# Making the gates chunk by chunk inside the first expert's pass

**Trace summary.** The page is one execution under the profiler, slowest core; times in us unless marked ns, Lnnn a source line. Parts: engine busy times, 40 slices in busy tenths (PEclk is TensorE's granted clock), DMA queues, the critical chain, the costliest instruction groups (busy, mean ns, idle before and its releaser), DMA issues. The chain is left out here.

```text
span 3685.0 us, 58925 instructions
## 1 busy us (share of the span) xinstructions
PE 3384.3 (92%) x19952; PEld 2973.1 (81%) x19952; DVE 2225.2 (60%) x4656; ACT 1086.9 (29%) x2467; POOL 501.1 (14%) x295
## 2 busy tenths in 40 slices
PE   8789898989896999959899878999999999999999
PEld 8688888888885888848888866888888888888887
DVE  7455555555554544446666676666666666666665
ACT  2233333333333222223333322222222222222222
POOL 2222222222210000021212220010101010000000
PEclk9889999999998999979999988999999999999999
DMA  1222222222211000045565520000000000000000
GB/s 29 46 32 41 38 41 38 41 38 41 38 27 51 1 1 0 1 120 135 132 144 128 130 73 35 0 23 0 23 0 23 0 23 0 23 1 22 0 19 26
DMA packets 83261, 145.88 MB, mean 40 GB/s; under 512 B 8336, under 2 KB 62717, under 8 KB 81439
## 3 DMA queue, kind: packets, MB, share of 16 engines
q1 hardware_dynamic: 83134, 144.08, 17.8%
HBM read 102.21 MB, written 41.84 MB: 39 GB/s over the span
## 5 line engine op out<-in xcount | busy, mean ns | idle before, releaser
L1790 PE MATMUL gm_down<-gm_w,gm_hh 128*125 128x512 f32 x2048 | 721.9, 394 | 5.3 <-DVE gm_hl L68 5.3
L1752 ACT ACTIVATE gm_hid<-gm_up,gm_b 128x500 f32<-128x500 f32 x512 | 347.5, 679 | 990.1 <-PE gm_up L1781 937.0
L1791 PE MATMUL gm_down<-gm_w,gm_hl 128*125 128x256 f32 x2048 | 575.0, 281 | 0.0
L1790 PEld LDWEIGHTS gm_down<-gm_w,gm_hh 128*125 128x125 f32 x2048 | 379.4, 185 | 103.3 <-DVE gm_hl L68 9.8
L1781 PE MATMUL gm_up<-gm_xh,gm_w1h 128*128 x1024 | 403.1, 394 | 14.0 <-ACT gm_hid L1752 12.3
L1781 PE MATMUL gm_up<-gm_xl,gm_w1h 128*128 x1024 | 401.3, 392 | 0.0
L1781 PE MATMUL gm_up<-gm_xh,gm_w1l 128*128 x1024 | 399.3, 390 | 0.0
L683 PE MATMUL at_score<-at_relx,at_qrow 128*128 128x112 f32 (+5 forms) x2048 | 395.7, 318 | 0.0
L1791 PEld LDWEIGHTS gm_down<-gm_w,gm_hl 128*125 128x125 f32 x2048 | 380.5, 186 | 2.9
L68 DVE TENSOR_TENSOR gm_hl<-gm_hid,gm_hh 128x500 fp32r<-128x500 f32 x512 | 347.8, 679 | 17.5
L580 ACT ACTIVATE at_prob<-at_score,at_nmax 128x112 f32<-128x112 f32 (+5 forms) x512 | 198.0, 392 | 519.9 <-DVE at_nmax L520 510.3
(11 more groups left out here) (259 smaller groups left out, 6430.2 us busy)
## 6 DMA issues: line engine op xcount, KB each, us to landing
at_qrep<-q_rows SPq DMA_DIRECT2D x256, 128.0 KB, 4.5
fe_stk<-z_pieces SPq DMA_DIRECT2D x16, 2048.0 KB, 16.2
gm_raw<-in_gm_w SPq DMA_DIRECT2D x16, 1024.0 KB, 5.0
z_pieces<-fe_zh SPq DMA_DIRECT2D x32, 256.0 KB
z_pieces<-fe_lin SPq DMA_DIRECT2D x32, 256.0 KB
z_pieces<-fe_sqh SPq DMA_DIRECT2D x32, 256.0 KB
z_pieces<-fe_sq SPq DMA_DIRECT2D x32, 256.0 KB
fe_stk<-z_pieces SPq DMA_DIRECT2D x16, 512.0 KB, 6.8
```

The lines of the kernel that those rows point to most:

```text
L1752: nc.scalar.activation(hid[f % 2][:, :], up[f % 4][:, 0:CHUNK], ACT.Relu, bias=b1[:, ds(e, 1), f:f + 1].rearrange("p a f -> p (a f)")).the ...
L1790: nc.tensor.matmul(down[t][0:ROWS, :], hh[:, f, rows], w2[:, f, :, :].rearrange("p a d -> p (a d)"), start=(f == 0), stop=False)
L1791: last = nc.tensor.matmul(down[t][0:ROWS, 0:D], hl[:, f, rows], w2h[:, f, :], start=False, stop=(f == FT - 1))
```

**Old kernel.**

- time, median of 3: 3693.87 us
- the profiled execution's own time / its span: 3686.79 us / 3685.0 us
- PE busy: 3384.3 us (92%)
- DVE busy: 2225.2 us (60%)
- ACT busy: 1086.9 us (29%)
- granted TensorE clock, mean over the span: 0.965
- window 2190 to 2225 us: PE busy, granted clock: 23.56 us, 0.80
- window 2225 to 2252 us: PE busy, granted clock: 16.31 us, 0.75
- window 2252 to 2300 us: PE busy, granted clock: 46.55 us, 0.93
- window 2300 to 2419 us: PE busy, DVE busy, granted clock: 119.00 us, 76.62 us, 1.00

**Reference program.**

```python
xt = layernorm(h).reshape(4000, 256)
gates = entmax_bisect(xt @ Wr + br)          # alpha 1.5, over the 8 experts
gates = where(gates > 1e-9, gates, 0)
hid = relu(einsum('td,edf->etf', xt, W1) + b1[:, None, :])
y = einsum('etf,efd->etd', hid, W2) + b2[:, None, :]
out = h + einsum('etd,te->td', y, gates)
```

**Modification.** The gate stage is gone as a stage of its own. The first expert's pass is unrolled over its 8 chunks. Around chunk j's up and down products it normalises, turns and splits chunk j+1, makes chunk j+1's logits as 500-column passes after the last up product, turns them back into rows between the first and the second tile of down products, and runs entmax for chunk j's 4 tiles, on VectorE, after the hidden values are split and before the gathering. In this pass two of the four up banks (a pair) serve the turning and the logits, so up products alternate between two banks; the odd hidden blocks' high parts are written by ScalarE with a second relu instead of by VectorE. The first weights are split by ScalarE (high), VectorE (low of w1) and GpSimd (low of w2). The other seven experts run as before in loops. The routed stage clears and frees its semaphores and adds a barrier of all engines. The entmax steps are the same ones on 4 tiles instead of 32.

```diff
@@ -77,13 +77,16 @@
 class Stage:
 
 
-    def __init__(self, nc, name):
-        self.nc, self.name, self.ctx = nc, name, ExitStack()
+    def __init__(self, nc, name, clear=False):
+        self.nc, self.name, self.ctx, self.clear, self.sems = nc, name, ExitStack(), clear, []
 
     def __enter__(self):
         return self
 
     def __exit__(self, *a):
+        if self.clear:
+            self.nc.clear_and_free_semaphores(self.sems)
+            self.nc.all_engine_barrier()
         return self.ctx.__exit__(*a)
 
     def sb(self, name, shape, dt=F32):
@@ -93,7 +96,10 @@
         return self.ctx.enter_context(self.nc.psum_tensor(f"{self.name}_{name}", shape, dt))
 
     def sem(self, name):
-        return self.ctx.enter_context(self.nc.semaphore(f"{self.name}_{name}"))
+        if not self.clear:
+            return self.ctx.enter_context(self.nc.semaphore(f"{self.name}_{name}"))
+        self.sems.append(self.nc.alloc_semaphore(name=f"{self.name}_{name}"))
+        return self.sems[-1]
 
 
 class RowStats:
@@ -762,7 +768,7 @@
 
 
...
-    with Stage(nc, "rt") as st:
+    with Stage(nc, "rt", clear=True) as st:
...
+class Entmax:
+
+    def __init__(self, nc, dve, st, chain, take_root):
+        self.nc, self.dve, self.chain, self.count, self.take_root = nc, dve, chain, 0, take_root
+        self.ranked, self.cut = st.sb("ranked", [P, CTILES, E1]), st.sb("cut", [P, CTILES, E1])
+        self.total, self.inverse = st.sb("total", [P, 2, CTILES, E1]), st.sb("inverse", [P, E1])
+        self.tau, self.mass, self.slope = (st.sb(n, [P, CTILES]) for n in ("tau", "mass", "slope"))
+        for k in range(E1):
+            self.step(nc.vector.memset(self.inverse[:, k:k + 1], 1.0 / (k + 1)))
+
+    def step(self, ins):
+
+        self.count += 1
+        ins.then_inc(self.chain, 1)
+        self.dve.wait_ge(self.chain, self.count)
+
+    def __call__(self, logit, root, gate):
+
+        r, v, step = slice(0, ROWS), self.nc.vector, self.step
+        ranked, cut, total, inverse = self.ranked, self.cut, self.total, self.inverse
+        tau, mass, slope = self.tau, self.mass, self.slope
+        wide = lambda t: t[r, :].unsqueeze(2).broadcast_to([ROWS, CTILES, E1])
+        per_k = inverse[r, :].unsqueeze(1).broadcast_to([ROWS, CTILES, E1])
+
+        def over(x):
+
+            step(v.tensor_tensor(cut[r, :, :], x, wide(tau), ALU.subtract))
+            step(v.tensor_scalar(cut[r, :, :], cut[r, :, :], 0.0, None, ALU.max))
+
+        for t in range(CTILES):
+            v.max(ranked[r, t, :], logit[r, t, :]).then_inc(self.chain, 1)
+        self.count += CTILES
+        self.dve.wait_ge(self.chain, self.count)
+        ...
+        step(v.tensor_scalar(root[r, :, :], root[r, :, :], 0.0, None, ALU.max))
+        self.take_root()
+        step(v.tensor_tensor(total[r, 0, :, :], total[r, 0, :, :], root[r, :, :], ALU.subtract))
+        ...
+        step(v.scalar_tensor_tensor(gate, cut[r, :, :], THRESH, cut[r, :, :], ALU.is_gt, ALU.mult))
...
-        logit, root = sb("logit", [P, TILES, E1]), sb("root", [P, TILES, E1])
+        logit, root = sb("logit", [P, CTILES, E1]), sb("root", [P, CTILES, E1])
+        xn = sb("xn", [P, CTILES, D])
+        wr, wrs, br = sb("wr", [P, DK, E1]), sb("wrs", [P, DK, 2, E1], R32), sb("br", [P, 1])
+        across = sb("across", [P, CHUNK])
         raw1, raw2 = sb("raw1", [P, DK, F1]), sb("raw2", [P, FT, D])
         w1h, w1l = sb("w1h", [P, DK, F1], R32), sb("w1l", [P, DK, F1], R32)
         w2 = sb("w2", [P, FT, 2, D], R32)
@@ -1647,22 +1544,19 @@
             since(sp, w2_split, e * 2)
             sp.dma_start(raw2[:, :, :], io["gm_w2"][ds(e, 1), :, :].rearrange("o (k p) f -> p (o k) f", p=P)).then_inc(raw2_loaded, 16)
 
-        def first_split(pool):
-            for raw, high, low, got, done in ((raw1, w1h[:, :, :], w1l[:, :, :], raw1_loaded, w1_split), (raw2, w2h, w2l, raw2_loaded, w2_split)):
-                pool.wait_ge(got, 16)
-                split_high(nc.gpsimd, high, raw[:, :, :]).then_inc(done, 1)
-                pool.wait_ge(done, 1)
-                split_low(nc.gpsimd, low, raw[:, :, :], high).then_inc(done, 1)
-
-        stage_gates(nc, io, H, mv, rstd, xh, xl, logit, ident, lambda sp: load(sp, 0), first_split)
         hid = [sb(f"hid{i}", [P, CHUNK]) for i in range(2)]
         hh, hl = sb("hh", [P, FT, CHUNK], R32), sb("hl", [P, FT, CHUNK], R32)
-        up = [ps(f"up{i}", [P, 512]) for i in range(4)]
+        up_pair = ps("up_pair", [P, DK, 512])
+        up = [ps("up0", [P, 512]), ps("up1", [P, 512]), up_pair[:, 0, :], up_pair[:, 1, :]]
+        wr_loaded, wr_split, xn_done, xt_mm, high_out, low_out, logit_mm, logit_out = (
+            sem(n) for n in ("wr_loaded", "wr_split", "xn_done", "xt_mm", "high_out", "low_out", "logit_mm", "logit_out"))
+        across_mm, across_out = sem("across_mm"), sem("across_out")
+        first_halved, first_high = sem("first_halved"), sem("first_high")
         down = [ps(f"down{i}", [P, 512]) for i in range(CTILES)]
 
         def experts(eng, body, prepare=lambda e: None, between=lambda e: None):
 
-            with eng.Fori(0, E1 - 1) as e:
+            with eng.Fori(1, E1 - 1) as e:
                 prepare(e)
                 with eng.Fori(0, NCHUNK) as j:
                     body(e, j, e * NCHUNK + j)
@@ -1671,10 +1565,15 @@
             with eng.Fori(0, NCHUNK) as j:
                 body(E1 - 1, j, (E1 - 1) * NCHUNK + j)
 
+        FIRST = NCHUNK * FT
+
         with nc.Block() as block:
 
             @block.sync
             def _(sp):
+                sp.dma_start(wr[:, :, :], io["ga_wr"].rearrange("(k p) e -> p k e", p=P)).then_inc(wr_loaded, 16)
+                sp.dma_start(br[0:E1, :], io["ga_br"]).then_inc(wr_loaded, 16)
+                load(sp, 0)
                 sp.dma_start(b1[:, :, :], io["gm_b1"].rearrange("p (e f) -> p e f", e=E1)).then_inc(b_loaded, 16)
                 sp.dma_start(b2[:, :, :].rearrange("p e d -> p (e d)"), io["gm_b2"].broadcast_to([P, E1 * D])).then_inc(b_loaded, 16)
 
@@ -1690,6 +1589,8 @@
 
             @block.gpsimd
             def _(pool):
+                pool.wait_ge(w2_split, 1)
+                split_low(nc.gpsimd, w2l, raw2[:, :, :], w2h).then_inc(w2_split, 1)
                 with pool.Fori(1, E1) as e:
                     for raw, high, low, done in ((raw1, w1h[:, :, :], w1l[:, :, :], w1_split), (raw2, w2h, w2l, w2_split)):
                         pool.wait_ge(done, e * 2 + 1)
@@ -1700,22 +1601,28 @@
                 dve.sem_inc(split, HIDS)
                 dve.sem_inc(added, BANKS)
 
+                roots = [0]
+
                 def take_root():
+                    roots[0] += 1
                     dve.sem_inc(root_ready, 1)
-                    dve.wait_ge(root_taken, 1)
-
-                entmax(nc, dve, st, chain, root, take_root, logit, gate)
-                dve.wait_ge(b_loaded, 32)
-
-                def body(e, j, c):
-                    for f in range(FT):
-                        k = c * FT + f
-                        dve.wait_ge(relued, k + 1 + BANKS)
-                        if f == 0:
-                            dve.wait_ge(down_mm, c * CTILES + DOWNS)
-                        split_high(nc.vector, hh[:, f, :], hid[f % 2][:, :]).then_inc(halved, 1)
-                        dve.wait_ge(halved, k + 1)
-                        split_low(nc.vector, hl[:, f, :], hid[f % 2][:, :], hh[:, f, :]).then_inc(split, 1)
+                    dve.wait_ge(root_taken, roots[0])
+
+                def normalise(j):
+                    since(dve, xt_mm, j)
+                    for t in range(CTILES):
+                        normalise_rows(nc, H, mv, rstd, xn[0:ROWS, t, :], j * CTILES + t).then_inc(xn_done, 1)
+
+                def low_parts(j):
+                    tok = slice(j * CHUNK, (j + 1) * CHUNK)
+                    dve.wait_ge(high_out, j + 1)
+                    split_low(nc.vector, xl[:, :, tok], up_pair[:, :, 0:CHUNK], xh[:, :, tok]).then_inc(low_out, 1)
+
+                def logits_out(j):
+                    dve.wait_ge(logit_mm, j + 1)
+                    nc.vector.tensor_copy(logit[0:ROWS, :, :], up_pair[0:ROWS, 1, 0:CTILES * E1].rearrange("p (t e) -> p t e", t=CTILES)).then_inc(logit_out, 1)
+
+                def gather(e, j, c):
                     for t in range(CTILES):
                         tile = j * CTILES + t
                         row = H[0:ROWS, ds(tile, 1), :].rearrange("p a d -> p (a d)")
@@ -1735,14 +1642,93 @@
                         dve.wait_ge(low_added, c * CTILES + t + 1)
                         nc.vector.scalar_tensor_tensor(row, down[t][0:ROWS, 0:D], g, row, ALU.mult, ALU.add).then_inc(added, 1)
 
+                entmax = Entmax(nc, dve, st, chain, take_root)
+                normalise(0)
+                dve.wait_ge(wr_loaded, 32)
+                split_high(nc.vector, wrs[:, :, 0, :], wr[:, :, :]).then_inc(wr_split, 1)
+                dve.wait_ge(wr_split, 1)
```

(199 more changed lines are left out.)

60 lines of the change are left out of this document (removed).

**Estimate beforehand.** TensorE was taken as the bound in the expert stage, at 22.46 us a chunk. 40 us of earlier start less 25 in the chunks and 1 for clear and barrier gave a 14 us gain: 3680 us, range 3656 to 3704.

**After the run.** The edit hardly moved the run time (-0.36%).

The changed kernel takes 3676.41 us (median of 13 runs, 3665.55 to 3683.72), beside 3687.02 us (13 runs) for the kernel before, measured in the same comparison: a ratio of 0.9964 (0.9946 to 0.9982), a small gain of 6.6 to 19.9 us.

A forecast was written before the change was run, and what follows sets the result against it.

The forecast's parts named there:

- The start: Ahead of the first expert: up products start near 2201 and the first down product near 2219, about 40 us earlier.
- The chunks: First expert's chunks: a period near 26 us instead of 22.5, so 7 x 3.6 = 25 us given back.
- the added passes: TensorE in each first-expert chunk: 8 transposes, 6 logit passes and 4 turns, an estimated 2.8 us.
- the pauses: First expert's chunks: waits of about 1 us, with two up banks whose odd ones ScalarE reads twice.
- Entmax behind the down products: VectorE, once per chunk: about 40 dependent steps, with the root about 9.3 us, nearly hidden behind 11.3 us of downs.
- The table switch around each square root: First expert's chunks: one reason VectorE's chain would not fit behind the downs, making the period 29 us.
- its slow case: First expert's chunks: VectorE's chain does not fit, period 29 us, 46 us given back, TensorE's clock falls, 3706 us; slower 0.21.
- The added clear and barrier: Added clear and barrier of the change: a cost of 1 to 2 us.

**Why the prediction was right, and where its terms were off.**

The forecast was 3680 us beside 3693.87, a gain of 14 us; measured were 3676.41 us beside 3687.02, a gain of 10.6 (6.6 to 19.9). In the traces the gain is smaller: 7.4 us in the stage, from the last reciprocal of rstd, where the gate work begins, to the end, less 0.6 us ahead of it for the clear and the barrier. The main cause of the outcome is a difference of large terms: the first down product comes 40.9 us earlier (28.6 us after the last rstd instead of 69.5), and of that 25.0 us are given back by the first expert's chunks and 9.0 us at the seam to the second expert. A step here goes from one chunk's first down product to the next chunk's, and the seam is the step from the first expert's last chunk to the second expert's first.

That the time came out within 4 us of the forecast is partly luck. The seam's 9.0 us were not foreseen, the kernel before was 6.9 us faster in the 13 runs than in the three that the forecast began from, and the range, 3656 to 3704 us, holds the unchanged kernel as well.

*The start, forecast about 40 us earlier.* Right: 40.9. But the prediction put it down to the up products starting as soon as one chunk is turned, and runs one step apart divide it otherwise. Taking the first weights' split off GpSimd, and nothing else, shortened the old stage by 8.9 us. Leaving out entmax as well shortened it by another 12.6 us: that is what entmax cost while it stood ahead of the experts. The rest of the head start is gate work moved, not saved: between the old kernel without these two costs (1474.4 us of stage) and the changed kernel without entmax (1482.2 us) stands the move of turning and logits into the chunks, with two up banks and ScalarE's second relu, and the chunks are the dearer place by 7.8 us. From there entmax added 6.2 us, 9.0 at the seam less smaller differences, which gives 1488.4. So -8.9 - 12.6 + 7.8 + 6.2 make the -7.4 us, to rounding. The -8.9 and the -7.4 rest on one trace of the kernel before, and in two traces of its gate stage the first up product stood 4.1 us apart.

*The chunks, forecast at 7 x 3.6 = 25 us.* The sum was right, 25.0 us, but not by its factors: the steps were 22.1 us before and not 22.5, which is a mean over 63 chunks with the seams and the program's end in it; six of the seven became 26.0 us, as forecast, so 3.9 more, and the seventh, with no next chunk to prepare, 23.6. The working behind it held: the added passes take about 2.8 us, as estimated, and the pauses 1.0 to 1.1 us, where about 1 was forecast.

*Entmax behind the down products, forecast 9.3 us.* Right: 9.4 us, and leaving it out changed the seven steps by 0.05 us.

*The table switch around each square root, named as part of the way to a slower kernel.* It did not come: the root takes 0.23 us on ScalarE between relus, and the last of the six table loads of the changed kernel's trace starts at 2175.03 us, ahead of the last rstd.
*The step that failed is that the forecast took the seven steps for the whole price* and let the seam to the loops pass as before. There GpSimd splits the second expert's weights, 4.6 us twice. In the kernel before, these splits hold VectorE there as well (four bias steps take 6.08 us instead of 1.67, a cast 4.27 instead of 0.42), but TensorE hardly waits for those steps, and the seam took 22.8 us. Now the last chunk's entmax stands there, two of its steps are held for 4.02 and 4.57 us until GpSimd is done, TensorE waits 4.19 us for hidden values and then runs 12 passes at its lower clock, and the step is 31.8 us long. With GpSimd splitting a sliver alone it fell to 22.07 us and the stage by 9.7 us. With the high part of w1 merely made earlier it stayed at 31.77 us, so the late weights, although TensorE waits 2.65 us for them, are not the cause. The forecast had late splits and a falling clock only in its slow case, and in every chunk; they came once, at the seam.

*The added clear and barrier, forecast 1 to 2 us.* They cost 0.6 us: VectorE's first step behind the routed stage comes after 0.93 us of idle time instead of 0.33, in all four traces of either kind.

**What to carry to other kernels.**

Before work is moved into the shadow of another engine, ask whether it was waiting or working where it stood: entmax was exposed and is now free in the chunks, but turning and logits were TensorE passes in either place and came out dearer. Look along a serial chain of small steps for one that lasts twenty times its usual time and compare its end with the ends of the other engines' long instructions; here a few lines that keep GpSimd off VectorE's busy stretch were worth as much as the whole rebuilding, within what the runs can tell. And sum a restructured loop to the seam behind it, since slack that another engine used there may be gone. A changed kernel with the second expert's split made whole on another engine was not run; with GpSimd splitting only a sliver the stage was 9.7 us shorter, and a whole split would give less as far as its work costs time elsewhere.

**What the runs showed of the hardware.**

A VectorE step beside a GpSimd split of 128x2048 fp32 is not slowed in proportion; it is held to the split's end, and shows as a busy instruction, not as a wait: at the seam of the changed kernel two entmax steps took 4.02 and 4.57 us instead of 0.17 and 0.16, each ending within 0.03 us of GpSimd's. Not every step is held: while the first of the two splits ran, a reduction and a reciprocal took their usual 0.19 and 0.18 us. The Trainium skill, SBUF — State Buffer, section SBUF: two separate sides, calls the port pair that the two engines share an exclusive lock for whole instructions, taken on VectorE's side by steps in a 2-port mode or with two SBUF inputs. The held step of 4.57 us has two SBUF inputs and agrees with that; in which mode the other steps ran no trace shows.

TensorE's clock stood at its lower level, 1.2 GHz, in the first passes of the first expert (granted clock 0.50 from 2189 to 2192 us) and at the upper one, 2.4 GHz, through the rest of its chunks (1.00 from 2196 to 2385 us). In the windows view of the changed kernel at the seam (busy time and count of PE, PEld, DVE, ACT and POOL, then the granted clock, DMA share and GB/s) it is at the lower one after the wait of 4.19 us, and not after the one of 2.65 us:

```profile
2399.00:2407.00 8.00, 8.00 (x35) 6.72 (x36) 7.69 (x15) 1.36 (x2) 4.03 (x1) 1.00 0.73 236
2407.00:2411.60 4.60, 0.43 (x2) 0.01 (x1) 4.53 (x11) 0.68 (x1) 0.00 (x0) 0.93 0.14 50
2411.60:2417.00 5.40, 5.39 (x13) 4.37 (x14) 5.09 (x11) 2.71 (x4) 0.00 (x0) 0.50 0.01 3
```

The 12 passes that follow come 0.42 us apart instead of 0.23, about 2.3 us in all.
